# Row product of a Householder loop split into the old transform's and a rank-one correction, with filling products on TensorE

### What is the reference?

```python
def _L0_gnn_ref(x, adj, Wg0, bg0, Wg1, bg1, ...):
    h = relu(einsum('ts,bsh->bth', adj, x @ Wg0 + bg0))
    h = relu(einsum('ts,bsh->bth', adj, h @ Wg1 + bg1))
    ...                                    # LSTMs over windows of 1 to 4 rows

def _L1_gnn_ref(features, A, W1, b1, W2, b2):
    deg = sum(A, axis=0) + sum(A, axis=1) - diagonal(A)
    d_inv_sqrt = where(deg > 0, rsqrt(deg), 0.0)
    L_norm = d_inv_sqrt[:, None] * (diag(deg) - A) * d_inv_sqrt[None, :]
    _, U = eigh(L_norm)                    # 128 x 128
    agg = einsum('mn,bnd->bmd', U.T, features)
    out = relu(agg @ W1 + b1) @ W2 + b2
    return einsum('nm,bmd->bnd', U, out)

x = x + _L0_gnn_ref(layernorm(x), adj, ...)    # x: 64 x 128 x 128 float32
x = x + _L0_ffn_ref(layernorm(x), ...)         # 8 experts, 2 per row
x = x + _L1_gnn_ref(layernorm(x), adj, ...)
x = x + _L1_ffn_ref(layernorm(x), ...)         # LSTM over the 128 rows
```

### What does the change do?

The row product is made in two parts that are accumulated in one PSUM bank: the new column (YC, now without the factor 1/SN) with Q_ as it was before this step's update, and then the column YN = -2 RV YC / |v|^2 with the row held in `xs`, which is what the update would have added. The update of Q_ on VectorE then waits for the first part to have read Q_ (`q_read`), not the row product for the update. The factor 1/SN and the tiny value are applied when VectorE takes the row out of PSUM, so the product L229 goes; `least` has 128 partitions for it. `xs` has two buffers. ScalarE evicts YC before it makes RV. GpSimd makes the sign (+1 or -1) in two operations, and the factor for a zero rest goes into VZ, the coefficient of the kept column, on GpSimd. TensorE makes four products of 128 x 512 in the setup, and one of 128 x 256 in each of the two places of a step in which the first layer has no product; their results are read by nothing.

```diff
--- before.py
+++ after.py
@@ -155,12 +155,14 @@
     dve0, pe0, act0 = sem("dve0"), sem("pe0"), sem("act0")
     tmp = sb("tmp", [N, N])
     sc = sb("sc", [N, 16])
-    minusA, Q_, least = sb("minusA", [N, N]), sb("Q_", [N, N]), sb("least", [1, N])
+    minusA, Q_, least = sb("minusA", [N, N]), sb("Q_", [N, N]), sb("least", [N, N])
     with nc.Block() as block:
         @block.tensor
         def _(pe):
             pe.wait_ge(dve0, 1)
             T.transpose(bank[0][:, 0:N], adj[:], ident).then_inc(pe0, 1)
+            for _ in range(4):
+                T.matmul(bank[3][:, 0:GW], ident, tab[:, 0:GW], start=True, stop=True)
             pe.wait_ge(dve0, 16)
             T.matmul(bank[1][:, 0:N], ones[:], tmp[:], start=True, stop=True).then_inc(pe0, 1)
 
@@ -208,14 +210,15 @@
     STEPS = N - 2
 
     names = ("x_ready row_ready rest_ready qx_ready norm_ready sign_ready zero_ready sn_ready rv_ready y_ready yc_ready "
-             "v0_ready unit_ready square_ready inverse_ready n_ready q_updated kept").split()
+             "v0_ready unit_ready vz_ready nonzero_ready ge_ready ry_ready yn_ready q_read square_ready inverse_ready n_ready q_updated kept").split()
     s = {n: sem(n) for n in names}
-    h = sb("h", [N, 16])
+    h = sb("h", [N, 20])
     col = lambda j: h[:, j:j + 1]
-    REST, NORM, SIGN, NZ, SN, QX, RV, YC, UNIT, SQ, INV, V0, NV = 0, 1, 2, 3, 4, 5, 6, 7, 8, 9, 10, 11, 13
-    xs, products1, products2 = sb("xs", [N, N]), sb("products1", [N, N]), sb("products2", [N, N])
-    head = xs[:, 0:1]
+    REST, NORM, SIGN, NZ, SN, QX, RV, YC, UNIT, SQ, INV, V0, GE, RY, YN, VZ, NV = *range(16), 17
+    xs, products1, products2 = sb("xs", [N, 2, N]), sb("products1", [N, N]), sb("products2", [N, N])
+    head = lambda t: xs[:, t % 2, 0:1]
     YB = bank[2]
+    AFTER = 256
     early = early_layers(sb)
     with nc.Block() as block:
         @block.sync
@@ -224,66 +227,81 @@
 
         @block.tensor
         def _(pe):
-            def least_row(t):
-
-                T.matmul(bank[t % 2][:, 0:N - 1 - t], ones[0:1, :], least[:, 0:N - 1 - t], start=True, stop=False)
-
-            least_row(0)
-            T.matmul(bank[0][:, 0:N - 1], A[:, 0:1].to_broadcast([N, N]), Q_[:, 1:N], start=False, stop=True)\
+            def busy(columns):
+
+                T.matmul(bank[3][:, 0:columns], ident, tab[:, 0:columns], start=True, stop=True)
+
+            T.matmul(bank[0][:, 0:N - 1], A[:, 0:1].to_broadcast([N, N]), Q_[:, 1:N], start=True, stop=True)\
                 .then_inc(s["x_ready"], 1)
             for t in range(STEPS):
-                early.products(pe, t, 0)
+                if not early.products(pe, t, 0):
+                    busy(256)
                 if t < STEPS - 1:
                     pe.wait_ge(s["qx_ready"], t + 1)
                     T.matmul(YB[:, 0:1], minusA[:], col(QX), start=True, stop=True).then_inc(s["y_ready"], 1)
-                    least_row(t + 1)
-                early.products(pe, t, 1)
+                if not early.products(pe, t, 1):
+                    busy(AFTER)
                 if t < STEPS - 1:
+                    nxt = bank[(t + 1) % 2][:, 0:N - 2 - t]
                     pe.wait_ge(s["yc_ready"], t + 1)
-                    pe.wait_ge(s["q_updated"], t + 1)
-                    T.matmul(bank[(t + 1) % 2][:, 0:N - 2 - t], col(YC).to_broadcast([N, N]), Q_[:, t + 2:N],
-                             start=False, stop=True).then_inc(s["x_ready"], 1)
+                    T.matmul(nxt, col(YC).to_broadcast([N, N]), Q_[:, t + 2:N], start=True, stop=False)\
+                        .then_inc(s["q_read"], 1)
+                    pe.wait_ge(s["yn_ready"], t + 1)
+                    T.matmul(nxt, col(YN).to_broadcast([N, N]), xs[:, t % 2, 1:N - 1 - t], start=False, stop=True)\
+                        .then_inc(s["x_ready"], 1)
 
         @block.scalar
         def _(act):
             for t in range(STEPS):
                 act.wait_ge(s["row_ready"], t + 1)
                 act.wait_ge(s["rest_ready"], t + 1)
-                S.activation(col(NORM), head, ACT.Sqrt, bias=col(REST), scale=head).then_inc(s["norm_ready"], 1)
+                S.activation(col(NORM), head(t), ACT.Sqrt, bias=col(REST), scale=head(t)).then_inc(s["norm_ready"], 1)
+                if t < STEPS - 1:
+                    act.wait_ge(s["y_ready"], t + 1)
+                    S.activation(col(YC), YB[:, 0:1], ACT.Copy).then_inc(s["yc_ready"], 1)
                 act.wait_ge(s["qx_ready"], t + 1)
                 act.wait_ge(s["sn_ready"], t + 1)
                 S.activation(col(RV), Q_[:, t + 1:t + 2], ACT.Identity, bias=col(QX), scale=col(SN))\
                     .then_inc(s["rv_ready"], 1)
-                if t < STEPS - 1:
-                    act.wait_ge(s["y_ready"], t + 1)
-                    act.wait_ge(s["unit_ready"], t + 1)
-                    S.activation(col(YC), YB[:, 0:1], ACT.Copy, scale=col(UNIT)).then_inc(s["yc_ready"], 1)
                 early.evictions(act, t)
                 act.wait_ge(s["n_ready"], t + 1)
+                act.wait_ge(s["vz_ready"], t + 1)
                 S.activation(Q_[:, t + 1:t + 2], col(NV + t % 2), ACT.Identity, bias=Q_[:, t + 1:t + 2],
-                             scale=col(V0 + t % 2)).then_inc(s["kept"], 1)
+                             scale=col(VZ + t % 2)).then_inc(s["kept"], 1)
 
         @block.gpsimd
         def _(g):
             for t in range(STEPS):
                 g.wait_ge(s["row_ready"], t + 1)
-                G.tensor_scalar(col(SIGN), head, 0.0, 2.0, ALU.is_ge, ALU.mult).then_inc(s["sign_ready"], 1)
+                G.tensor_scalar(col(GE), head(t), 0.0, 2.0, ALU.is_ge, ALU.mult).then_inc(s["ge_ready"], 1)
+                g.wait_ge(s["ge_ready"], t + 1)
+                G.tensor_scalar(col(SIGN), col(GE), 1.0, None, ALU.subtract).then_inc(s["sign_ready"], 1)
                 g.wait_ge(s["rest_ready"], t + 1)
-                G.tensor_scalar(col(NZ), col(REST), 0.0, -2.0, ALU.is_gt, ALU.mult).then_inc(s["zero_ready"], 1)
+                G.tensor_scalar(col(NZ), col(REST), 0.0, None, ALU.is_gt).then_inc(s["nonzero_ready"], 1)
+                g.wait_ge(s["nonzero_ready"], t + 1)
+                g.wait_ge(s["v0_ready"], t + 1)
+                if t > 1:
+                    g.wait_ge(s["kept"], t - 1)
+                G.tensor_tensor(col(VZ + t % 2), col(V0), col(NZ), ALU.mult).then_inc(s["vz_ready"], 1)
 
         @block.vector
         def _(v):
             def wait(name, n):
                 v.wait_ge(s[name], n)
 
+            V.memset(col(UNIT), 1.0).then_inc(s["unit_ready"], 1)
             for t in range(STEPS):
                 early.scalars(v, t)
                 W = N - 1 - t
-                row, rest, R = xs[:, 0:W], xs[:, 1:W], Q_[:, t + 2:N]
-                v0, nv = col(V0 + t % 2), col(NV + t % 2)
+                row, rest, R = xs[:, t % 2, 0:W], xs[:, t % 2, 1:W], Q_[:, t + 2:N]
+                nv = col(NV + t % 2)
                 wait("x_ready", t + 1)
-                V.tensor_copy(row, bank[t % 2][:, 0:W]).then_inc(s["row_ready"], 1)
+                wait("unit_ready", t + 1)
+                V.scalar_tensor_tensor(row, bank[t % 2][:, 0:W], col(UNIT), least[:, 0:W], ALU.mult, ALU.add)\
+                    .then_inc(s["row_ready"], 1)
                 wait("row_ready", t + 1)
+                if t:
+                    wait("nonzero_ready", t)
                 V.scalar_tensor_tensor(products1[:, 1:W], rest, 1.0, rest, ALU.mult, ALU.mult,
                                        accum_out=col(REST)).then_inc(s["rest_ready"], 1)
                 if t:
@@ -292,23 +310,31 @@
                                        accum_out=col(QX)).then_inc(s["qx_ready"], 1)
                 wait("sign_ready", t + 1)
                 wait("norm_ready", t + 1)
-                V.tensor_scalar(col(SN), col(NORM), col(SIGN), col(NORM), ALU.mult, ALU.subtract)\
-                    .then_inc(s["sn_ready"], 1)
+                V.tensor_tensor(col(SN), col(NORM), col(SIGN), ALU.mult).then_inc(s["sn_ready"], 1)
                 wait("sn_ready", t + 1)
+                if t:
+                    wait("vz_ready", t)
+                V.tensor_tensor(col(V0), col(SN), head(t), ALU.add).then_inc(s["v0_ready"], 1)
+                wait("v0_ready", t + 1)
+                wait("rest_ready", t + 1)
+                V.tensor_scalar(col(SQ), col(V0), col(V0), col(REST), ALU.mult, ALU.add).then_inc(s["square_ready"], 1)
+                wait("square_ready", t + 1)
+                V.reciprocal(col(INV), col(SQ)).then_inc(s["inverse_ready"], 1)
+                wait("rv_ready", t + 1)
+                if t < STEPS - 1:
+                    wait("yc_ready", t + 1)
+                    V.tensor_tensor(col(RY), col(RV), col(YC), ALU.mult).then_inc(s["ry_ready"], 1)
+                    wait("ry_ready", t + 1)
+                    wait("inverse_ready", t + 1)
```

(20 more changed lines are left out.)

### What does the profiler show before the change?

One profiled execution on the slowest core, in us unless ns is written; L12 is line 12 of the kernel. 1 busy time (PEld: TensorE's weight loads), 2 busy tenths in 40 slices (PEclk: granted clock), 3 DMA queues, 4 the chain that ended last, 5 costly groups with the idle time before them and its releaser, 6 DMA issues. The chain is left out here.

```text
span 2152.6 us, 27229 instructions
## 1 busy us (share of the span) xinstructions
PE 1727.7 (80%) x6687; PEld 1088.3 (51%) x6687; DVE 1328.7 (62%) x5219; ACT 925.5 (43%) x2475; POOL 273.1 (13%) x480
## 2 busy tenths in 40 slices
PE   2555999996465778989936999999998556999998
PEld 1444667775122234422235677777766434555554
DVE  3656444445888888887575889883064677344443
ACT  2663444444362333423311466666666113233332
POOL 0111111101000000000001233333333001001000
PEclk9999999999987889999965999999999786899999
DMA  5000000000000000000010000000000000000000
GB/s 161 1 1 0 1 1 1 1 1 1 0 0 0 0 1 0 0 0 1 0 39 0 1 0 0 0 0 0 0 1 1 0 0 0 5 16 10 19 10 19
DMA packets 14544, 15.89 MB, mean 7 GB/s; under 512 B 1780, under 2 KB 11768, under 8 KB 13816
## 3 DMA queue, kind: packets, MB, share of 16 engines
q1 hardware_dynamic: 14456, 14.95, 2.6%
HBM read 10.75 MB, written 4.19 MB: 7 GB/s over the span
## 5 line engine op out<-in xcount | busy, mean ns | idle before, releaser
L1275 PE MATMUL psum<-wide,Wih 128*128 128x512 f32 (+1 forms) x504 | 323.2, 758 | 119.9 <-DVE win_o L1329 61.5
L1542 PEld LDWEIGHTS psum<-Whh,hT 128*128 128x128 f32 x2048 | 248.4, 192 | 61.7 <-issue 55.4
L1542 PE MATMUL psum<-Whh,hT 128*128 128x128 f32 x2048 | 249.3, 275 | 0.0
L1525 PE MATMUL psum<-wide,Wih 128*128 (+1 forms) x516 | 242.7, 593 | 1.1 <-PEq L1449 1.1
L1275 PEld LDWEIGHTS psum<-wide,Wih 128*128 128x128 f32 x504 | 103.2, 209 | 249.2 <-issue 100.3
L1573 ACT ACTIVATE scaled<-psum,weight 128x128 f32<-128x128 f32 x512 | 145.9, 369 | 125.5 <-PE psum L1542 125.5
L1594 POOL TENSOR_TENSOR total<-total,scaled 128x512 f32<-128x512 f32 x112 | 143.0, 1277 | 244.8 <-ACT scaled L1573 244.8
L1559 ACT ACTIVATE hT<-psum,b 128x512 f32<-128x512 f32 x258 | 167.6, 695 | 6.9 <-PE psum L1525 5.7
L244 PEld LDWEIGHTS psum<-Q_,h 128*128 128x128 f32 x250 | 65.4, 314 | 148.1 <-ACT h L260 76.9
L1278 PE MATMUL psum<-win_o,Whh 128*128 128x512 f32 (+1 forms) x288 | 137.4, 559 | 0.0
L244 PE MATMUL psum<-Q_,h 128*128 128x126 f32 (+62 forms) x250 | 81.3, 423 | 69.6 <-DVE Q_ L312 68.7
(11 more groups left out here) (535 smaller groups left out, 3034.6 us busy)
## 6 DMA issues: line engine op xcount, KB each, us to landing
out<-x SPq DMA_DIRECT2D x16, 256.0 KB, 3.4
tab<-in_tables SPq DMA_DIRECT2D x1, 1378.5 KB, 6.0
Wih<-in_Wih SPq DMA_DIRECT2D x1, 1024.0 KB, 5.1
Whh<-in_Whh SPq DMA_DIRECT2D x1, 1024.0 KB, 7.8
Wih<-in_W SPq DMA_DIRECT2D x1, 1024.0 KB, 6.2
Whh<-in_W SPq DMA_DIRECT2D x1, 1024.0 KB, 8.3
L_gnn_Wg<-in_L_gnn_Wg SPq DMA_DIRECT2D x2, 64.0 KB, 5.8
L_gnn_W<-in_L_gnn_W SPq DMA_DIRECT2D x2, 64.0 KB, 3.8
```

The costliest lines, as they stand in the source:

```text
L1275: mm = T.matmul(bank[4 * j + gate][:, 0:cols], wih[:, w], at(p, batches, count, i * 2 + j, s), start=True, stop=s == 0)
L1525: T.matmul(bank[2 * (n % 2) + c][:, :], prm["W1"][:, e * HIDDEN + c * N:e * HIDDEN + (c + 1) * N], xnT[:, bass.ds(g, 1), :].rearrange("p a ...
L1542: mm = T.matmul(bank[4 + e % 2][:, at], hT[e % 2][c][:, at], prm["W2"][:, w:w + DIM], start=c == 0, stop=c == 1)
```

### How fast was the old version?

| | |
|---|---|
| time, median of 3 runs | 2154.72 us (2153.98 to 2154.9) |
| profiled execution | 2154.37 us, span 2152.6 us |
| PE busy / DVE busy / ACT busy over the span | 80% / 62% / 43% |
| PE busy, stretch 50 to 75 us | 13.56 of 25 us, granted clock 1.00 |
| PE busy, stretch 250 to 300 us | 47.36 of 50 us, granted clock 1.00 |
| DVE busy, stretch 250 to 300 us | 22.76 of 50 us |
| PE busy, stretch 1950 to 2000 us | 46.71 of 50 us, granted clock 1.00 |

### What did the forecast say?

The prediction took the serial tridiagonal loop, its ring and TensorE's low clock, as the bound: 156, 224 and 23 us make about 403 against 521, 118 us less, 2 given back in the setup; forecast 2042 us, range 2015 to 2110.

### What happened to the run time?

Change in run time: -3.8%.

The kernel after takes 2074.01 us (median of 4 runs, 2068.23 to 2077.0) against 2154.35 us before in the same measurement: ratio 0.9624, 95% interval 0.9600 to 0.9648, or 80 us less. Its own runs lie 9 us apart, those of before 1 us in this measurement and 7 us over the 13 runs of a later one (2147.95 to 2155.11).

What follows compares the result with a forecast made beforehand.

Steps and rivals of the forecast that it cites:

- The loop ran at the lower level before: Tridiagonal loop: TensorE at 1.2 GHz despite printed clock 1.00, as two 128x512 products take 2.08 us there, 1.02 at 706 us.
- The fillers hold the upper level: Tridiagonal loop: unused products hold TensorE at 2.4 GHz; product pair about 0.35 us less, bare step 3.0 us.
- the first 49 steps: Start of the tridiagonal loop: forecast to take 156 us in all after the change.
- the 16 steps with four squares on ScalarE: Steps of the tridiagonal loop forecast to stay near 3.4 us each.
- the next 68: Loop steps with graph-layer products: from about 4.45 to 3.3 us each, 224 us in all.
- The mixed course: Tridiagonal loop: clock high only in some stretches, time between forecast and low-clock case; no chance of its own given.
- Cost of fillers at the lower level: TensorE's queue in the loop: at low clock each 256-column filler pair costs over 1 us ahead of two row products.
- The rival of the forecast: Tridiagonal loop: clock stays low, time 2205 us; the prediction gave slower a chance of 0.18.
- The ring: Each loop step: taking the update of Q off the dependent chain, with a shorter sign operation, saves 0.3 us.
- Products in the setup: Setup before the loop: fillers give TensorE work there; 2 us given back in the setup.

### Why was the prediction right on the direction, and where its size was off?

The loop reduces a matrix in 125 dependent steps, and each step is a ring: row copy, sums, small operations, row product, next row copy. The change takes the update of Q off this ring (below, the old ring is the one with the update, the new ring the one without), and lays products whose result is not used (fillers) into TensorE's queue. The kernel after was forecast at 2042 us (2015 to 2110). It took 2074.01 us: the direction and the range held, and 80 us of the forecast 112 came.

**Main cause.** The gain has two parts of about the same size. The shorter ring (the update of Q behind the row product, a rank-one product in its place) gives 41 us alone: with every filler left out the kernel took 2113.33 us against 2154.25. In steps 2 to 48 the time from the last small operation to the row product fell there from 0.80 to 0.30 us, and the rest of the step grew by 0.07 us. Fillers of 256 columns on top give 39 us more: they raise the granted clock of TensorE between 225 and 420 us to 0.72, where the kernel without them has 0.54, and the 64 steps in which TensorE also makes the first layer's products fall from 4.26 to 3.52 us each. These fillers pay only with the shorter ring: on the old ring they gave 3 us (2151.44 us, ratio 0.9988), and the clock there stayed near 0.5.

**The loop ran at the lower level before: right, and against the printed clock.** The page shows 1.00 for the loop, but a pair of 128x512 products took 2.08 us in it and 1.02 us at 706 us. The level was read from these durations. With fillers of 512 columns the changed loop shows 1.00 from 50 to 150 us, and its pair takes 1.10 us.

**"The fillers hold the upper level": this step failed.** The forecast of 2042 us took the loop to run at 2.4 GHz throughout. It did not: from 50 to 180 us the granted clock was 0.51, which is the lower level (1.2 GHz) with hardly a break, and from 200 to 420 us 0.71, a mixture of both. With fillers of 512 columns the level held (1.00 from 50 to 150 us, 0.91 from 200 to 420 us), the loop took 400.2 us against the forecast 403, and the whole kernel 2022.42 us. That the two loops agree is in part luck, as terms of the sum cancel there: the first 49 steps were put at 156 us and took 166 (the first two wait for x and take 21.7 us, which the sum had as two ordinary steps; the 16 steps with four squares on ScalarE were put near 3.4 us and took 2.98), and the next 68 were put at 224 us and took 212. The subtraction is off too: 118 us less and 2 us given back make 2038 us, not 2042. The mixed course, high in some stretches, was named in the prediction as lying between, and it is what came.

**Cost of fillers at the lower level: mis-sized.** The rival of the forecast was a clock that stays low, with 0.4 us more a step and 2205 us, because a filler pair takes over 1 us of a queue in which two row products follow. In steps 2 to 48, where the clock did stay low, a step took 3.45 us after against 3.75 before: the fillers cost 0.13 us (3.32 us without them) and the ring still won. Where the low stretch reaches into the steps with the first layer's products, steps 49 to 52 took 18.1 us with the fillers and 18.1 us without. What was wrong was adding the latency of each product: two row pairs of 0.62 us each follow one another 0.42 us apart (starts 51.14 and 51.56), and most of the filler's 1.0 us lies in time that TensorE spent waiting before. So with fillers of 256 columns this rival was no danger. With 512 columns it is one: on the old ring, at a clock of 0.55, steps 49 to 64 took 5.04 us each, against 4.48 before.

**The ring: right on average, wrong in its parts.** It was put at 0.3 us less a step. Without fillers the loop is 35 us shorter, 0.28 us a step, but that is 0.43 us in steps 2 to 48 (3.75 to 3.32) and 0.19 in the 64 with the first layer's products (4.45 to 4.26). Before, 0.78 us passed from the start of the last small operation (119.41) to the row product (120.19 us); with the change and no filler it is 0.27 us (122.44 to 122.71), as the timelines of two such steps read:

```profile
119.41 0.27 DVE L310 TENSOR_SCALAR h<-h 128x1 f32<-128x1 f32 x1
119.72 0.33 DVE L312 SCALAR_TENSOR_TENSOR Q_<-xs,h,Q_ 128x103 f32<-128x103 f32 x1
120.19 0.73 PE L244 MATMUL psum<-Q_,h 128*128 128x103 f32 x2 [0.86 <-DVE Q_ L312]
```

```profile
122.44 0.21 DVE L327 TENSOR_SCALAR h<-h 128x1 f32<-128x1 f32 x1
...
122.71 0.75 PE L248 MATMUL psum<-xs,h 128*128 128x99 f32 x2
```

**Products in the setup.** They were given 2 us of cost. With the new ring the first row was taken out at 16.85 us with them and at 16.60 us in the kernel without any filler, so they cost about 0.2 us there; with the old ring it came at 18.93 us with them and at 17.38 without, 1.6 us later. They bought nothing that the runs can show: the clock they raised was lost at 19 us, in the first steps, and with 512-column fillers the kernel took 2026.9 us without them and 2022.42 with them, one run each, where repeated runs of the kernel after lie 9 us apart.

**Outside the loop.** Of the 82.9 us less in span, 7 us lie in stages that were not touched. About 4 are in the last LSTM, whose clock rose some 5 us into its loop and not 14; the forecast had nothing for this. It goes with the new row product and not with the fillers: 309.0 us for this stage without any filler too, 313.1 us with the old row product and fillers.

**What stays open.** Why the same fillers of 256 columns raise the clock on the new ring and hardly on the old one was not taken apart, so this step of the cause is measured and not explained. The new ring differs in three ways that could matter: shorter steps, one more 128-row product, and no product of one row. In the run of the old ring with 512 columns the clock also fell to 0.55 for some 100 us and then rose to 0.80, though the steps differ there in nothing but the number of columns of their row. The ring's share was measured as a whole: the product of one row that went and the other order on ScalarE were not put back one by one. In steps 2 to 48 the trace leaves little for them, as all but 0.07 us of the step outside the stretch from the last small operation to the row product is as before.

### What carries over to other kernels?

Where TensorE serves a chain of short dependent products, read the clock level from the duration of one shape at two places of the trace, and test filler products at two widths. Here those of 256 columns cost 0.13 us a step where the clock stayed low and gave 39 us in all, and those of 512 columns took 52 us more off (one run). Shorten the ring first, as the fillers of 256 columns were worth 3 us on the long ring and 39 us on the short one. When an extra product joins the queue, charge it by the distance between the starts of two products, not by its latency.

### What did the runs show of the hardware?

- In these traces the printed granted clock is 1.00 ahead of the first change of level, whatever the level is. In the run with 512-column fillers and none in the setup it prints 1.00 for the whole of 0 to 25 us, while its pair of 512 columns took 2.06 us at 18.44 us and 1.10 us at 22.64 us. In the run without fillers the product with minusA took 0.58 us at 180 us, where 1.00 is printed, and 0.59 us at 305 us, where 0.50 is printed.
- In the kernel after, TensorE was busy for 24.84 of 25 us at a granted clock of 0.50; with the 512-column fillers it was busy for 48.68 of 50 us at 1.00. The Trainium skill (TensorE: Matmul & The Clock Gate, "Part 1: The HAM clock gate") says that the gate gives 1.2 or 2.4 GHz by how busy the engine has lately been. The trace agrees on the two levels (2.06 and 1.10 us for the same pair); the busy share of the profile did not show which of them a stretch would get.
- Runs of the kernels with the new ring, in which the clock changes level, lie 7 to 11 us apart over four runs each. The kernel before is not much steadier: 1 us over four runs, but 7 us over 13.
